# Loading, statistics and the first projection in one block by parts; the second core's x normalised one tile a step

## The edit

`start_block` now contains the projection: statistics, root and inverse are made in five parts of 8, 8, 16, 16 and 16 tiles, and each part's chunks go on as soon as it is done. Of a chunk's four tiles VectorE normalises two, ScalarE one (as x times rstd plus `lean`) and GpSimd one; GpSimd makes the queries by place from the queries in SBUF; there are three places for normalised chunks instead of two. Two row buffers are cleared in this block from ScalarE's queue. In core1 even tiles are normalised on GpSimd and odd ones on VectorE, one a step, twelve steps ahead; ScalarE copies the transposed queries at another phase; the third row buffer is cleared at its start and the fourth in four pieces at steps 3, 5, 7 and 9.

```diff
@@ -174,21 +174,27 @@
     v.scalar_tensor_tensor(var, sq, 0.25, var, ALU.mult, ALU.add).then_inc(s_var, 1)
 
 
-def start_block(nc, g, io):
-
-
-
-
-
-
+def start_block(nc, g, io, wq):
+
+    parts = ((0, 8), (8, 16), (16, 32), (32, 48), (48, 64))
+    part_of = [p for p, (first, end) in enumerate(parts) for _ in range(first, end, PER_CHUNK)]
     with ExitStack() as stack:
         m = Mem(nc, stack, "start", g)
         pieces = 8
+        per = TILES // pieces
         half, sq, var = (m.sb(n, [PARTS, TILES]) for n in ("half", "sq", "var"))
-        s_const, s_stat = m.sem("constants_in"), m.sem("stats_done")
+        w = m.sb("w", [PARTS, D])
+        xn = m.sb("xn", [PARTS, 3, CTOK])
+        p_t, p_q = (m.ps(n, [PARTS, 2, CTOK]) for n in ("p_t", "p_q"))
+        s_const, s_w, s_stat, s_set = (m.sem(n) for n in (
+            "constants_in", "weights_in", "stats_done", "constants_set"))
         s_x = [m.sem(f"x_in{n}") for n in range(pieces)]
-        s_v, s_var, s_root = m.sem("vector_step"), m.sem("variance"), m.sem("root")
-        per = TILES // pieces
+        s_v, s_var, s_root, s_rstd = (m.sem(n) for n in ("vector_step", "variance", "root", "rstd_ready"))
+        s_xn, s_xn_act, s_xn_pool = (m.sem(n) for n in ("xn_ready", "xn_third", "xn_fourth"))
+        s_tr, s_src, s_proj, s_qt, s_qi = (m.sem(n) for n in (
+            "transposed", "source_kept", "queries_done", "queries_kept", "queries_by_place"))
+        lean = m.sb("lean", [PARTS, TILES])
+        s_lean = m.sem("lean_ready")
         with nc.Block() as block:
             @block.sync
             def _(sp):
@@ -198,29 +204,155 @@
                                  io["x"][:, q * per:(q + 1) * per, :]).then_inc(s_x[q], 16)
                     if q == 0:
                         sp.dma_start(g.const[:], io["const"]).then_inc(s_const, 16)
-                for q in range(pieces):
-                    sp.wait_ge(s_x[q], 16)
-
-            @block.scalar
-            def _(act):
-                act.wait_ge(s_var, 1)
-                nc.scalar.activation(half[:], var[:], ACT.Sqrt).then_inc(s_root, 1)
+                    if q == 1:
+                        sp.dma_start(w[:], io[wq]).then_inc(s_w, 16)
+
+            @block.gpsimd
+            def _(pool):
+                nc.gpsimd.memset(g.zero[:], 0.0).then_inc(s_set, 1)
+                def normed(n):
+                    if n < CHUNKS:
+                        pool.wait_ge(s_rstd, part_of[n] + 1)
+                        need(pool, s_tr, n - 2)
+                        t = n * PER_CHUNK + 3
+                        nc.gpsimd.tensor_scalar(
+                            xn[:, n % 3, 3 * D:], g.x[:, t, :], g.mean[:, t:t + 1],
+                            g.rstd[:, t:t + 1], ALU.subtract, ALU.mult).then_inc(s_xn_pool, 1)
+                normed(0)
+                normed(1)
+                for n in range(CHUNKS):
+                    normed(n + 2)
+                    pool.wait_ge(s_qt, n + 1)
+                    nc.gpsimd.tensor_copy(
+                        g.qi[:, :, n * CSEQ:(n + 1) * CSEQ].rearrange("p i b -> p b i"),
+                        g.qt[:, n * CTOK:(n + 1) * CTOK].rearrange("p (b i) -> p b i", i=SEQ)
+                        ).then_inc(s_qi, 1)
+                nc.gpsimd.memset(g.v2[:, :, :, :, DH], 1.0).then_inc(s_set, 1)
 
             @block.vector
             def _(dve):
                 v = nc.vector
-                for q in range(pieces):
-                    dve.wait_ge(s_x[q], 16)
-                    for t in range(q * per, (q + 1) * per):
+
+                def stats(p):
+                    for t in range(*parts[p]):
+                        if t % per == 0:
+                            dve.wait_ge(s_x[t // per], 16)
                         v.bn_stats(g.stat[:, t, :], g.x[:, t, :]).then_inc(s_stat, 1)
-                dve.wait_ge(s_stat, TILES)
-                moments(v, dve, g, half, sq, var, s_v, s_var)
+
+                def variance(p):
+                    dve.wait_ge(s_stat, parts[p][1])
+                    moments(v, dve, g, half, sq, var, s_v, s_var, slice(*parts[p]), 6 * p)
+
+                def inverse(p):
+                    part = slice(*parts[p])
+                    dve.wait_ge(s_root, p + 1)
+                    v.reciprocal(g.rstd[:, part], half[:, part]).then_inc(s_rstd, 1)
+                    dve.wait_ge(s_rstd, p + 1)
+                    v.scalar_tensor_tensor(lean[:, part], g.mean[:, part], -1.0, g.rstd[:, part],
+                                           ALU.mult, ALU.mult).then_inc(s_lean, 1)
+
+                def normed(first, end):
+                    for n in range(first, end):
+                        need(dve, s_tr, n - 2)
+                        for u in range(2):
+                            t = n * PER_CHUNK + u
+                            v.tensor_scalar(xn[:, n % 3, u * D:(u + 1) * D], g.x[:, t, :], g.mean[:, t:t + 1],
+                                            g.rstd[:, t:t + 1], ALU.subtract, ALU.mult).then_inc(s_xn, 1)
+                stats(0)
+                variance(0)
+                stats(1)
+                inverse(0)
+                normed(0, 2)
+                variance(1)
+                stats(2)
+                inverse(1)
+                normed(2, 4)
+                variance(2)
+                stats(3)
+                inverse(2)
+                normed(4, 6)
+                variance(3)
+                normed(6, 8)
+                stats(4)
+                inverse(3)
+                normed(8, 10)
+                variance(4)
+                normed(10, 12)
+                inverse(4)
+                normed(12, CHUNKS)
                 dve.wait_ge(s_const, 16)
-                v.memset(g.zero[:], 0.0).then_inc(s_stat, 1)
-                v.tensor_copy(g.neg[:], g.const[:, C_NEG:C_NEG + 128]).then_inc(s_stat, 1)
-                v.tensor_copy(g.delta[:], g.const[:, C_DELTA:C_DELTA + 32]).then_inc(s_stat, 1)
-                dve.wait_ge(s_root, 1)
-                v.reciprocal(g.rstd[:], half[:]).then_inc(s_v, 1)
+                v.tensor_copy(g.neg[:], g.const[:, C_NEG:C_NEG + 128]).then_inc(s_set, 1)
+                v.tensor_copy(g.delta[:], g.const[:, C_DELTA:C_DELTA + 32]).then_inc(s_set, 1)
+
+            @block.scalar
+            def _(act):
+                def root(p):
+                    part = slice(*parts[p])
+                    act.wait_ge(s_var, p + 1)
+                    nc.scalar.activation(half[:, part], var[:, part], ACT.Sqrt).then_inc(s_root, 1)
+
+                def normed(n):
+                    if n < CHUNKS:
+                        act.wait_ge(s_lean, part_of[n] + 1)
+                        need(act, s_tr, n - 2)
+                        t = n * PER_CHUNK + 2
+                        nc.scalar.activation(xn[:, n % 3, 2 * D:3 * D], g.x[:, t, :], ACT.Identity,
+                                             bias=lean[:, t:t + 1], scale=g.rstd[:, t:t + 1]
+                                             ).then_inc(s_xn_act, 1)
+
+                def source(n):
+                    if n < CHUNKS:
+                        act.wait_ge(s_tr, n + 1)
+                        nc.scalar.copy(g.kt[:, n * CTOK:(n + 1) * CTOK], p_t[:, n % 2, :]).then_inc(s_src, 1)
+
+                def queries(first, end):
+                    for n in range(first, end):
+                        normed(n + 2)
+                        source(n + 1)
+                        act.wait_ge(s_proj, n + 1)
+                        nc.scalar.copy(g.qt[:, n * CTOK:(n + 1) * CTOK], p_q[:, n % 2, :]).then_inc(s_qt, 1)
+                root(0)
+                normed(0)
+                normed(1)
+                root(1)
+                source(0)
+                queries(0, 1)
+                root(2)
+                queries(1, 4)
+                act.wait_ge(s_set, 1)
+                for rows in g.xs_dram[:2]:
+                    nc.scalar.dma_start(
+                        rows.rearrange("(p r) d -> p r d", p=PARTS),
+                        bc(g.zero[:].rearrange("p (o d) -> p o d", o=1), PARTS, BLOCKS, D)
+                        ).then_inc(g.s_cleared, 16)
+                root(3)
+                queries(4, 8)
+                root(4)
+                queries(8, CHUNKS)
+
+            @block.tensor
+            def _(pe):
+                pe.wait_ge(s_const, 16)
+
+                def turn(n):
+                    if n < CHUNKS:
+                        pe.wait_ge(s_xn, 2 * (n + 1))
+                        pe.wait_ge(s_xn_act, n + 1)
+                        pe.wait_ge(s_xn_pool, n + 1)
+                        need(pe, s_src, n - 1)
+                        for u in range(PER_CHUNK):
+                            last = nc.tensor.transpose(p_t[:, n % 2, u * D:(u + 1) * D],
+                                                       xn[:, n % 3, u * D:(u + 1) * D],
+                                                       g.const[:, C_ID:C_ID + 128])
+                        last.then_inc(s_tr, 1)
+                turn(0)
```

(71 more changed lines are left out.)

## The computation

```python
def _layernorm(x, axis=-1, eps=1e-05):
    m = jnp.mean(x, axis=axis, keepdims=True)
    v = jnp.var(x, axis=axis, keepdims=True)
    return (x - m) / jnp.sqrt(v + eps)
...
        q = (x @ Wq).reshape(b, s, h, dh).transpose(0, 2, 1, 3)
        k = (x @ Wk).reshape(b, s, h, dh).transpose(0, 2, 1, 3)
        v = (x @ Wv).reshape(b, s, h, dh).transpose(0, 2, 1, 3)
...
    x = x + _L0_attn_ref(_layernorm(x, axis=-1), L0_attn_Wq, L0_attn_Wk, L0_attn_Wv, L0_attn_Wo, L0_attn_rel_emb)
    x = x + _L0_xattn_ref(_layernorm(x, axis=-1), ctx_1024, ctx_1024)
    x = x + _L0_ffn_ref(_layernorm(x, axis=-1), L0_ffn_Wr, L0_ffn_br, L0_ffn_W1, L0_ffn_b1, L0_ffn_W2, L0_ffn_b2, L0_ffn_W3, L0_ffn_b3)
```

## The kernel as it stood

| what | value |
|---|---|
| median of three runs | 1624.38 us |
| profiled execution, own time | 1624.97 us |
| its span | 1623.0 us |
| PE busy | 1457.7 us (90%) |
| ACT busy | 1071.3 us (66%) |
| DVE busy | 1065.7 us (66%) |
| POOL busy | 597.0 us (37%) |

### Its profile

One profiled execution on the slowest core, in us unless ns is written; L12 is line 12 of the kernel. 1 busy time (PEld: TensorE's weight loads), 2 busy tenths in 40 slices (PEclk: granted clock), 3 DMA queues, 4 the chain that ended last, 5 costly groups with the idle time before them and its releaser, 6 DMA issues. The chain is left out here.

```text
span 1623.0 us, 45263 instructions
## 1 busy us (share of the span) xinstructions
PE 1457.7 (90%) x16376; PEld 1133.8 (70%) x16377; DVE 1065.7 (66%) x2833; ACT 1071.3 (66%) x2121; POOL 597.0 (37%) x633
## 2 busy tenths in 40 slices
PE   3899959999879998899999689999989899997998
PEld 2688837777657776678888556666655577775776
DVE  6333338888757777754447579997755577776863
ACT  3523258899577876527777556767645888885584
POOL 0000013333277775377777575511110344441000
PEclk9999979999989999769999779999999999998999
DMA  7599977777431110425556411100012222221011
GB/s 247 129 241 239 241 204 202 211 210 205 120 106 52 46 45 25 158 69 165 163 160 162 130 43 27 27 1 1 1 25 76 63 64 63 61 62 67 1 40 65
DMA packets 187953, 171.06 MB, mean 105 GB/s; under 512 B 22320, under 2 KB 172336, under 8 KB 185264
## 3 DMA queue, kind: packets, MB, share of 16 engines
q1 hardware_dynamic: 174496, 149.94, 33.2%
q0 software_dynamic: 8192, 16.79, 3.6%
q10 hardware_dynamic: 5136, 2.62, 0.6%
HBM read 88.02 MB, written 67.11 MB: 96 GB/s over the span
## 5 line engine op out<-in xcount | busy, mean ns | idle before, releaser
L782 POOL TENSOR_TENSOR core_spread<-core_top,g_delta 128x512 bf16<-128x512 bf16 x192 | 200.2, 1043 | 326.8 <-DVE core_top L859 280.7
L846 DVE TRANSPOSE_TENSOR_REDUCE core_top<-core_p_s 128x32 bf16<-128x1024 f32 x192 | 239.9, 1250 | 106.2 <-PE core_p_s L1015 103.9
L1015 PEld LDWEIGHTS core_p_s<-core_qm,core_kst 64*128 64x128 f32 x3072 | 192.5, 193 | 79.3 <-issue 76.9
L906 ACT ACTIVATE core_prob<-core_p_s 128x1024 f32<-128x1024 f32 x192 | 196.3, 1023 | 67.9 <-PE core_p_s L984 63.5
L1015 PE MATMUL core_p_s<-core_qm,core_kst 64*128 64x128 f32 x3072 | 229.3, 290 | 9.5 <-ACT core_qm L946 6.9
L1033 PE MATMUL core_p_o<-core_vb,core_prob 128*64 128x36 f32 x6144 | 216.8, 227 | 11.1 <-DVE core_on L879 10.5
L1033 PEld LDWEIGHTS core_p_o<-core_vb,core_prob 128*64 128x64 f32 x6144 | 195.6, 138 | 37.2 <-issue 14.0
L934 ACT ACTIVATE core_kst<-attn_kt,g_const 128x256 f32 (+1 forms) x384 | 163.1, 496 | 12.4 <-PEq L529 12.1
L1265 POOL DMA_INDIRECT rows_to_experts<-moe_xn,experts_index x128 | 124.6, 973 | 62.3 <-issue 38.7
L1086 POOL DMA_INDIRECT experts_yg<-rows_of_experts,experts_index x128 | 124.8, 975 | 38.5 <-issue 37.6
L984 PE MATMUL core_p_s<-core_spread,g_neg 128*128 128x512 bf16 x384 | 116.6, 386 | 10.3 <-POOL core_spread L782 10.3
(11 more groups left out here) (287 smaller groups left out, 2791.9 us busy)
## 6 DMA issues: line engine op xcount, KB each, us to landing
bias_scratch<-bias_keep SPq DMA_DIRECT2D x64, 512.0 KB, 6.7
core_bt<-bias_scratch SPq DMA_DIRECT2D x64, 512.0 KB, 5.0
core_vb<-attn_v SPq DMA_DIRECT2D x384, 36.0 KB, 1.9
moe_xb<-rows_to_experts SPq DMA_DIRECT2D x80, 128.0 KB
rows_of_experts<-experts_yb SPq DMA_DIRECT2D x80, 128.0 KB, 1.9
depths_mask<-in_mask SPq DMA_DIRECT2D x64, 128.0 KB
rows_to_experts<-g_zero SPq DMA_DIRECT2D x3, 2560.0 KB, 19.4
g_x<-in_x SPq DMA_DIRECT2D x8, 512.0 KB, 6.2
```

The costliest lines, as they stand in the source:

```text
L782: nc.gpsimd.tensor_tensor(spread[:, par, :, :], bc(top2[:, par, :].rearrange("p (n o) -> p n o", o=1), PARTS, 16, 32), bc(g.delta[:].rearr ...
L846: v.tensor_reduce(top[:, par, :], p_s[:, slot, :, :].rearrange("p g (n c) -> p (g n) c", c=32), AX.X, ALU.max, apply_transpose=True).then_ ...
L906: nc.scalar.activation(prob[:, par, :, :, :, :, :].rearrange("p g b h r i -> p (g b h r i)"), p_s[:, ph % SLOTS, :, :].rearrange("p g c -> ...
L1015: last = mm(p_s[:, slot, half, at:at + 2 * SEQ], kst[rows, gs, 2 * sub + b, jh, :], qm[rows, gs, 2 * sub + b, :], start=not mask and at == ...
```

## Measured

New time over old: 0.9963, so close to no change.

The changed kernel takes 1618.6 us, the median of five runs (1616.03 to 1620.1), against 1625.51 us for the kernel before on the same chip: a ratio of 0.9963, 95% interval 0.9948 to 0.9978. It is faster by 0.4%, somewhat less than half of the 0.9% forecast, and lies just outside the range given (1603 to 1618). The profiled execution has a span of 1618.3 us after 1623.0.

A forecast was written before the change was run, and what follows sets the result against it. It took ScalarE's copies to pace the old start, VectorE and GpSimd to limit the new one, and TensorE, 97% busy, the second core's loop. Sum: 1624.4 - 10 (start) - 4 (second core) = 1610.5 us as stated, range 1603 to 1618.

The forecast's parts named there:

- The new start: Start and first projection: its block ends near 46 us rather than 56, 10 us gained.
- Earlier first chunk: Start: the first projection chunk goes after eight tiles instead of after statistics of all x; TensorE had begun at 23.45 us.
- GpSimd's costs: Start: a tile 0.78 us and a permuted copy of 512 elements 1.1 us, 1.9 us a chunk.
- the danger named: Start: GpSimd's permuted f32 copy takes 3 us, sixteen chunks end at 70 us, time 1634 us; chance of slower 0.05.
- The clears called harmless: Start: two row clears instead of three leave before the bias stage; no collision expected.
- the extra issues on ScalarE: Issues of cleared rows moved to ScalarE: called small, with no time given.
- The end of the start's block: Start: last inverse near 34 us, then four tiles and six copies in 10 us, ones for v another 1; near 46.
- the end of VectorE's work: Start: statistics 12.5 us, 32 tiles 9 us, five rounds at 2 us; about 32 from 4.65, so 37 to 38.
- Scores of the second core 3 us earlier: Second core's start: VectorE takes every second tile and ScalarE prepares keys before copying queries; scores start about 3 us earlier.
- ScalarE's new order: Second core's start: keys prepared before queries are copied, one of two reasons for scores about 3 us earlier.
- One microsecond in the loop: Second core's steady loop: GpSimd's four-tile bursts (3.1 us) vanish, but TensorE is already 97% busy, so only 1 us gained.

## Review

### Why the prediction was wrong

**The gain is the second core's.** With its normalisation alone changed, and start and clears as before, the kernel took 1617.76 us, 0.996 of the kernel before (0.9946 to 0.9974); the whole change took 1618.6, 0.9963. The second core's stage went from 202.72 to 194.75 us with that alone and to 193.32 with the whole change. The new start, from which 10 of 14 us were expected, brought none, as ScalarE was held in the middle of it: the first bias matmul came 2.05 us later, at 60.73 instead of 58.68. That the total still came within 1 us of the range is luck: the start fell short by 12 us and the second core gave 5.4 more than forecast, while the first core, whose code is the same, came out 3.6 us shorter and the router stage 3.9 longer.

**Earlier first chunk: right.** Statistics by parts let TensorE begin at 9.94 us instead of 23.45. GpSimd's costs were nearly met: a tile took 0.86 us in the median (0.78 to 1.12) for 0.78, the permuted copy 1.07 for 1.1, so the danger named, a copy of 3 us, did not come.

**The clears called harmless: the step that failed.** The forecast counted the cleared rows of the start as DMA traffic and expected no collision; it gave the two issues moved to ScalarE no time. It called the extra issues on ScalarE small, which held in the second core only, where the quarters, sent one at a time, took 0.37 us each. The second issue held ScalarE 7.42 us while the first transfer was on its way, and nothing of the projection moved from 25.4 to 31 us. With the same two clears issued from SyncE, held just as long (7.37 us), the first bias matmul came at 53.62 us and the kernel took 1611.39 us, 0.9925 of the kernel before (0.9903 to 0.9946). The warning stood in the profile before, where SyncE's three issues of these transfers took 17.21 us together and nothing waited for them:

```profile
21.05 17.21 SPq L284 DMA_DIRECT2D rows_to_experts<-g_zero  x3
```

The Trainium skill, in "DMA: Bandwidth & Descriptors", section "Issuing engines are not separate DMA queues", says that issuing from several engines only saves the sequencer's time to start a transfer, usually small beside the transfer. The traces agree that the queue makes no difference to the transfer: the second clear landed 19.2 us after its issue from ScalarE and 19.3 from SyncE. The issue is not small here, 7.4 us.

**The end of the start's block, forecast at 46 us: too early even without that.** With the clears on SyncE, GpSimd's last instruction there, the fill of ones for v, ended at 51. That fill took 1.96 us where 1 was put, and with it set at the beginning the first bias matmul came a further 1.73 us earlier, at 51.89. This is 6.8 us better than before, where 10 were forecast. The rest is pace. The last inverse began at 33.2 us, close to the 34 forecast, but GpSimd then had eight copies and five tiles left, where six and four were put, and from 34.09 to 45.02 us five chunks took 2.2 us each where 1.9 was put. In the trace GpSimd's copy of the queries waits for ScalarE, and TensorE's transposes wait for GpSimd's tile; no run tested this. Small slips of the sum did not matter: its terms give about 45 us for this end rather than 46, 36.7 for the end of VectorE's work rather than 37 to 38, and a total of 1610.4 us rather than 1610.5.

**Scores of the second core 3 us earlier: right.** They came 2.7 us earlier in their stage. With all tiles on GpSimd, one a step, they came as late as before, so it needs VectorE's half of the tiles; ScalarE's new order (keys before the copy of the queries), the other reason given, did nothing by itself.

**One microsecond in the loop, because TensorE was 97% busy: the other step that failed.** That GpSimd's bursts of four tiles would vanish was foreseen; what they cost was put too low. The loop, from its first scores to the stage's end, gave 6.7 us. One burst in the trace before, with the product for the running maximum behind it and the matmul that needs the product:

```profile
539.09 3.12 POOL L769 TENSOR_SCALAR core_xn<-g_x,g_mean,g_rstd 128x128 f32<-128x128 f32 x4
...
540.57 0.17 DVE L859 TENSOR_REDUCE core_top<-core_top 128x16 bf16<-128x32 bf16 x1
...
542.17 1.04 POOL L782 TENSOR_TENSOR core_spread<-core_top,g_delta 128x512 bf16<-128x512 bf16 x1
...
543.27 0.60 PE L984 MATMUL core_p_s<-core_spread,g_neg 128*128 128x512 bf16 x2 [0.34 <-POOL core_spread L782]
```

The product's input is ready at 540.74 us, but GpSimd is at its burst until 542.2. TensorE's waits for these products over the whole loop (us in total, times, longest), before and after:

```profile
PE core_p_s L984 <- POOL core_spread L782: 6.2, 14, 1.7
```

```profile
PE core_p_s L1045 <- POOL core_spread L830: 1.7, 1, 1.7
```

The longest stands at the loop's start in both. The other 13, one for each burst in the loop, made 4.5 us of idle time, and a round of four steps went from 11.65 to 11.23 us without them: 13 times 0.41 us is 5.3. With the tiles spread one a step but all on GpSimd the loop took 186.6 us instead of 191.9, which is these 5.3 us. The whole change took 185.2; the runs do not separate what gave the last 1.4, as with the second core's normalisation alone changed the loop took 186.6 too. So TensorE's being 97% busy was no reason for 1 us: over such a loop the idle 3% are some 5 us. The Trainium skill's "Perfetto Trace Analysis", section "Identifying the Most-Contended Engine", says that matmul busy time is not a good measure of how near to its limit a kernel is, as matmuls are pipelined. The trace bears this out only in part: 2.06 of 80 us were idle before (2.6%), and a round became 3.6% shorter.

**What was not forecast: the router stage, 3.9 us longer.** Here is TensorE's first work in it, two groups of 32 small matmuls, from the timelines before, after, and with the clears on SyncE:

```profile
656.62 3.77 PE L1296 MATMUL moe_p_l<-layers_wr,moe_xt 128*128 128x8 f32 x32
...
665.29 5.46 PE L1296 MATMUL moe_p_h<-layers_wr,moe_xt 128*128 128x8 f32 x32
```

```profile
647.22 6.83 PE L1358 MATMUL moe_p_l<-layers_wr,moe_xt 128*128 128x8 f32 x32
...
659.42 6.83 PE L1358 MATMUL moe_p_h<-layers_wr,moe_xt 128*128 128x8 f32 x32
```

```profile
640.60 3.97 PE L1359 MATMUL moe_p_l<-layers_wr,moe_xt 128*128 128x8 f32 x32
...
649.48 4.96 PE L1359 MATMUL moe_p_h<-layers_wr,moe_xt 128*128 128x8 f32 x32
```

The two groups cost 4.4 us more after the change (13.66 against 9.23). The granted clock there was 0.50, the level of 1.2 GHz, from 642 to 666 us, while before it stood between 0.50 and 0.93. This is no price of the change that the runs can pin down: with the clears on SyncE and the same second core the stage took 274.96 us, as before (275.08), and with the second core alone 278.18.

**Left open.** The first core, whose code is the same, took 227.71 us before, 224.15 after, and 225.2 to 227.2 in the other four traces; these 3.6 us, and 1.7 in the stages after the memory block (413.2 to 415.6 over all six), were not traced to a cause.

### What to carry to other kernels

An engine that issues a large transfer behind another can be held for a good part of the first one's way, so look at how long the issues took where they stand now before they move to an engine that has work: three issues held SyncE for 17 us and nothing waited, two of them on ScalarE made the next stage 7 us later. A few per cent of idle time on TensorE are worth microseconds in a long loop, so ask what that idle time waits for, and look for an engine that puts several long operations ahead of the one that the loop needs. Put one operation a step there rather than a burst; sharing it with another engine brought the start of the loop forward.

### What the runs showed of the hardware that had not been expected

The hold at the issue was the same on both queues, 7.42 us on ScalarE's and 7.37 on SyncE's for the second of two transfers of 2.56 MB; the quarters of 0.64 MB, issued one at a time in the second core, took 0.37 us each.

TensorE's clock in the router fell out differently from kernel to kernel with nothing changed in that stage: 275.0 or 275.1 us in two traces, 278.1 to 279.0 in four. In all six TensorE had been idle for 6.5 to 7.4 us just before. Such a step hides gains of its own size: with the ones set early, the 2.45 us gained by the router's start do not show in the total.
